# Smaller first pieces of tokens and patch weights, fewer zero products, and context scaling inside PSUM

**Trace summary.** One profiled execution on the slowest core, in us unless ns is written; L12 is line 12 of the kernel. 1 busy time (PEld: TensorE's weight loads), 2 busy tenths in 40 slices (PEclk: granted clock), 3 DMA queues, 4 the chain that ended last, 5 costly groups with the idle time before them and its releaser, 6 DMA issues.

```text
span 249.9 us, 5265 instructions
## 1 busy us (share of the span) xinstructions
PE 244.0 (98%) x2050; PEld 221.1 (88%) x2050; DVE 170.2 (68%) x381; ACT 141.3 (57%) x277; POOL 79.2 (32%) x88
## 2 busy tenths in 40 slices
PE   8999998999999999999999999999999999999995
PEld 7878886999999999788898998999989998899995
DVE  0499989997898769999836899955326533522521
ACT  2449535996689765667964544458445544645400
POOL 3279888031000656771201100002006850800000
PEclk9999999999999999999999999999999999999999
DMA  7996754311021051345610000003100550000011
GB/s 237 367 299 223 249 153 105 70 48 41 0 31 15 3 167 27 104 130 81 174 41 0 4 0 0 3 0 120 52 0 4 166 168 0 3 0 0 0 45 42
DMA packets 26136, 19.81 MB, mean 79 GB/s; under 512 B 13808, under 2 KB 21632, under 8 KB 26112
## 3 DMA queue, kind: packets, MB, share of 16 engines
q1 hardware_dynamic: 26112, 19.48, 26.7%
HBM read 17.64 MB, written 1.05 MB: 75 GB/s over the span
## 4 chain that ended last, share of the span: by engine, by line
PE 88%; DVE 10%; issue 1%; POOL 0%; ACT 0%
PE psum L389 84%; DVE hid_l L936 2%; DVE nk L820 2%; DVE acc L880 1%; DVE nk L886 1%; PE psum L480 1%; DVE bnst L808 1%; PE psum L455 1%; PE psum L451 1%; PE psum L429 1%; DVE acc L961 1%; PE psum L498 1%; DVE nk L878 1%; POOL rstd L723 0%; DVE mv L809 0%
## 5 line engine op out<-in xcount | busy, mean ns | idle before, releaser
L936 DVE TENSOR_TENSOR hid_l<-hid,hid_h 128x512 fp32r<-128x512 f32 (+1 forms) x80 | 53.5, 680 | 46.6 <-ACT hid L671 46.3
L670 ACT ACTIVATE hid_h<-psum,keep_sb 128x512 fp32r<-128x512 f32 (+1 forms) x80 | 48.1, 601 | 64.9 <-PE psum L389 62.7
L389 PE MATMUL psum<-w2h,hid_h 128*128 128x256 f32 x256 | 72.9, 285 | 0.0
L389 PE MATMUL psum<-w2h,hid_l 128*128 128x256 f32 x256 | 72.4, 283 | 0.0
L389 PE MATMUL psum<-w2l,hid_h 128*128 128x256 f32 x256 | 72.4, 283 | 0.0
L389 PE MATMUL psum<-x2t_h,w1h 128*128 128x512 f32 (+1 forms) x160 | 58.0, 362 | 0.2 <-ACT hid L671 0.2
L389 PE MATMUL psum<-x2t_l,w1h 128*128 128x512 f32 (+1 forms) x160 | 56.0, 350 | 0.0
L389 PE MATMUL psum<-x2t_h,w1l 128*128 128x512 f32 (+1 forms) x160 | 55.5, 347 | 0.0
L389 PEld LDWEIGHTS psum<-w2h,hid_h 128*128 128x128 f32 x256 | 48.9, 191 | 2.1
L389 PEld LDWEIGHTS psum<-w2l,hid_h 128*128 128x128 f32 x256 | 48.9, 191 | 1.8
L389 PEld LDWEIGHTS psum<-w2h,hid_l 128*128 128x128 f32 x256 | 48.9, 191 | 0.0
(11 more groups left out here) (95 smaller groups left out, 287.6 us busy)
## 6 DMA issues: line engine op xcount, KB each, us to landing
raw<-w SPq DMA_DIRECT2D x48, 256.0 KB, 2.9
xt<-x_t SPq DMA_DIRECT2D x6, 384.0 KB, 5.1
head_sb<-head_t SPq DMA_DIRECT2D x3, 384.0 KB, 3.6
out<-acc SPq DMA_DIRECT2D x8, 128.0 KB, 2.1
vs<-vt SPq DMA_DIRECT2D x24, 32.0 KB, 2.1
b_sb<-b_rows SPq DMA_DIRECT2D x1, 512.0 KB, 5.9
head_sb<-x_t SPq DMA_DIRECT2D x1, 384.0 KB, 7.4
hid<-first SPq DMA_DIRECT2D x1, 256.0 KB, 4.4
```

Source lines behind the costliest of these rows:

```text
L389: return pe.matmul(o, a, b, start=first, stop=last, skip_group_check=not group)
L670: act.activation(hid_h[:, fc, 0:width], ps, ACT.Relu, bias=b1)
L936: dve.tensor_tensor(hid_l[:, fc, 0:width], hid[:, k % HR, 0:width], hid_h[:, fc, 0:width].bitcast(F32), ALU.subtract).then_inc(hidl_ready, 1)
```

**Old kernel.**

- median of 3 runs: 252.26 us (251.52 to 252.31)
- the profiled execution's own time: 251.75 us
- its span in the profile: 249.9 us
- TensorE matmul busy: 244.0 us, 98% of the span
- VectorE busy: 170.2 us, 68%
- ScalarE busy: 141.3 us, 57%
- GpSimd busy: 79.2 us, 32%
- granted TensorE clock: 1.000
- chain of waits, share of TensorE / VectorE: 88% / 10%

**Task.**

```python
h = einsum('bnf,of->bno', patches(x), W) + b + pos_emb      # 1,024 tokens x 256

# attention on layernorm(h), 16 heads of 16, per image, causal over its 16 tokens
q_c = rms_norm(W_UQ (W_DQ xh));  q = [q_c, W_QR q_c]
k_c, v = split(W_UKV (W_DKV xh));  k = [rms_norm(k_c), W_KR xh]
ctx = softmax(q k^T * HD**-0.5 + causal) v
h = h + W_O ctx

# experts on z = layernorm(h): 256 -> 1024 -> 256, four experts
u = sigmoid(z Wu + bu);  k = clip(ceil(4 u), 1, 4)
y[e] = relu(z W1[e] + b1[e]) W2[e] + b2[e]
h = h + sum over i = 1..4 of where(k >= i, u / i, 0) * y[(s + i - 1) % 4]   # s: place in the sequence
```

**Modification.** The first tokens and patch weights are laid out chunk by chunk and loaded in four pieces, of 2, 2, 1 and 1 chunks, instead of three of 2. The zero products are 6 instead of 8, and use one zeroed tile of 128 columns for both operands, so that half as many columns are zeroed. The tokens of group 4, which reuse the space of the first ones, are written in rows of 128 values instead of 256. In `context` the product of the weighted values and the reciprocal sums is written back to PSUM, and the addition reads it there and `acc` in SBUF, with no copy in `kbuf`. The orders of the engines' steps are the same.

```diff
--- before.py
+++ after.py
@@ -39,7 +39,7 @@
 MASK_FROM = 2
 
 SPREAD_FROM = 2
-WARM = 8
+WARM = 6
 
 
 
@@ -122,8 +122,7 @@
 VALUE = {"wuv": (0, 256), "wo": (256, 256 + HD)}
 VALUE_W = 256 + HD
 
-PIECES = KF // 2
-PIECE_W = 2 * P + 2 * D
+PIECES = ((0, 2), (2, 4), (4, 5), (5, 6))
 
 
 KEEP = {}
@@ -146,7 +145,7 @@
 
         keep_sb = sb("keep_sb", [P, KEEP_W])
         raw = sb("raw", [P, RAW, 512])
-        head_sb = sb("head_sb", [P, PIECES, PIECE_W])
+        head_sb = sb("head_sb", [P, KF, P + D])
         xt = sb("xt", [P, XR - 1, KF, P])
         pos = sb("pos", [P, D])
         wbd = sb("wbd", [P, 4, P])
@@ -209,10 +208,10 @@
             return hid[:, 2, i * P:(i + 1) * P]
 
         def patches_t(g, c):
-            return head_sb[:, c // 2, (c % 2) * P:(c % 2 + 1) * P] if g % XR == 0 else xt[:, g % XR - 1, c, :]
+            return head_sb[:, c, 0:P] if g % XR == 0 else xt[:, g % XR - 1, c, :]
 
         def patch_weights(c):
-            return head_sb[:, c // 2, 2 * P + (c % 2) * D:2 * P + (c % 2 + 1) * D]
+            return head_sb[:, c, P:P + D]
 
         psum = ctx.enter_context(nc.psum_tensor("psum", [P, 8, 512], F32))
         bank = [psum[:, i, :] for i in range(8)]
@@ -236,7 +235,7 @@
 
         ld_keep, ld_late, ld_value, ld_first, ld_b2 = sem("ld_keep"), sem("ld_late"), sem("ld_value"), sem("ld_first"), \
             sem("ld_b2")
-        ld_piece = [sem(f"ld_piece{i}") for i in range(PIECES)]
+        ld_piece = [sem(f"ld_piece{i}") for i in range(len(PIECES))]
         ld_x = [sem(f"ld_x{i}") for i in range(XR)]
         ld_raw = [sem(f"ld_raw{i}") for i in range(RAW)]
         st_out = sem("st_out")
@@ -325,7 +324,7 @@
                 if g % XR:
                     sp.dma_start(xt[:, g % XR - 1, :, :], x[g]).then_inc(ld_x[g % XR], 16)
                 else:
-                    sp.dma_start(head_sb[:, :, 0:2 * P], x[g].rearrange("p (a c) t -> p a (c t)", c=2)).then_inc(ld_x[0], 16)
+                    sp.dma_start(head_sb[:, :, 0:P], x[g]).then_inc(ld_x[0], 16)
 
             def load_w(i):
                 m, q = divmod(i, 4)
@@ -353,8 +352,8 @@
             def load_b2():
                 sp.dma_start(b2_sb[:, :, :].rearrange("p e d -> p (e d)"), b2).then_inc(ld_b2, 16)
 
-            for i in range(PIECES):
-                sp.dma_start(head_sb[:, i, :], head[i]).then_inc(ld_piece[i], 16)
+            for i, (a, b) in enumerate(PIECES):
+                sp.dma_start(head_sb[:, a:b, :], head[:, a:b, :]).then_inc(ld_piece[i], 16)
             late = KEEP["wu"][0]
             sp.dma_start(keep_sb[:, 0:late], keep[:, 0:late]).then_inc(ld_keep, 16)
             sp.dma_start(value_columns(0, VALUE_W), value).then_inc(ld_value, 16)
@@ -408,8 +407,9 @@
                 r.then_inc(setup_pe, 1)
 
             def patch(g, c):
-                if g == 0 and c % 2 == 0:
-                    pe.wait_ge(ld_piece[c // 2], 16)
+                for i, (a, _) in enumerate(PIECES):
+                    if g == 0 and c == a:
+                        pe.wait_ge(ld_piece[i], 16)
                 if c == 0:
                     if g:
                         pe.wait_ge(ld_x[g % XR], 16 * (g // XR + (1 if g % XR else 0)))
@@ -549,7 +549,7 @@
 
             pe.wait_ge(scratch_ready, 1)
             for _ in range(WARM):
-                mm(bank[1][:, 0:P], vt[:, 0, 0, :], vt[:, 0, 1, :], True, True)
+                mm(bank[1][:, 0:P], vt[:, 0, 0, :], vt[:, 0, 0, :], True, True)
             for kind, *at in program(PE_ORDER):
                 if kind == "patch":
                     patch(*at)
@@ -875,9 +875,10 @@
                 dve.wait_ge(ctx_done, g + 1)
                 cx = main_bank(g)[:, 0:H * (HD + 1)].rearrange("p (h d) -> p h d", d=HD + 1)
                 link(dve.reciprocal(rsum[:, gg, :], cx[:, :, HD]))
-                link(dve.tensor_tensor(heads(kbuf[:, gg, :]), cx[:, :, 0:HD],
+
+                link(dve.tensor_tensor(cx[:, :, 0:HD], cx[:, :, 0:HD],
                                        rsum[:, gg, :].unsqueeze(2).to_broadcast([P, H, HD]), ALU.mult))
-                link(dve.tensor_tensor(acc[:, g, :], acc[:, g, :], kbuf[:, gg, :], ALU.add))
+                link(dve.tensor_tensor(heads(acc[:, g, :]), cx[:, :, 0:HD], heads(acc[:, g, :]), ALU.add))
                 stats(g, GROUPS + g).then_inc(stats2_ready, 1)
 
             def logits(g):
@@ -964,7 +965,7 @@
                         r.then_inc(acc_ready, 1)
                 taken[0] = banks_before(n + 1)
 
-            dve.memset(vt[:, 0, :, :], 0.0).then_inc(scratch_ready, 1)
+            dve.memset(vt[:, 0, 0, :], 0.0).then_inc(scratch_ready, 1)
             for kind, *at in program(DVE_ORDER):
                 if kind == "position":
                     setup_position()
@@ -1023,7 +1024,7 @@
     x = x.transpose(0, 2, 4, 6, 1, 3, 5).reshape(GROUPS, KF, P, P)
     x = np.ascontiguousarray(x.transpose(0, 2, 1, 3))
     wtok = np.ascontiguousarray(a["L0_tok_W"].reshape(D, KF, P).transpose(2, 1, 0))
-    head = np.ascontiguousarray(np.concatenate([x[0].reshape(P, PIECES, 2 * P), wtok.reshape(P, PIECES, 2 * D)], axis=2).transpose(1, 0, 2))
+    head = np.ascontiguousarray(np.concatenate([x[0], wtok], axis=2))
     at = {k[len("L0_attn_"):]: v for k, v in a.items() if k.startswith("L0_attn_")}
 
     def chunks(w):
```

**After the run.** Run time stayed within half a per cent, down by 0.22%.

The changed kernel took 251.35 us (median of 22 runs, 250.86 to 251.89) beside 252.01 us of the kernel before (22 runs): a ratio of 0.9978, with a 95% interval of 0.9969 to 0.9986, so about 0.55 us (0.35 to 0.78 us) less; the two medians themselves lie 0.66 us apart. The profiled execution has a span of 249.4 us, against 249.9 us before.

What follows compares the result with a forecast made beforehand. TensorE, busy for 98% of the span, was taken to set the time. From 252.26 us, 0.7 us for the context and 0.0 us for the start gave about 251.5 us, range 250.5 to 252.5.

Steps and rivals of the forecast that it cites:

- 0.7 us from the context: Context step: reading PSUM shortens VectorE's addition, counted as 0.7 us, between TensorE's 0.54 us wait and VectorE's 1.03 us.
- nothing from the start: Kernel start: patch products begin about 0.9 us earlier, but setup products still wait for ScalarE's constants copy; 0.0 us.
- the 1.03 us less on VectorE bring 0.7 us on TensorE: Context step: addition falls from 1.45 to 0.42 us; TensorE's transposes and projection hang on that chain, so 0.7 us.
- the collision is in every execution: Context step: the profiled addition's 1.45 us beside GpSimd's subtraction, against 0.42 us, was used for the 1.03 us saving.
- The feared loss: Start: constants 0.4 us later, patch products at slow pace, VectorE saving becoming another wait; about 253.1 us, slower chance 0.12.
- scaling inside PSUM costs the same: Context step: the scaling written back in PSUM was taken at the same length as before.

**Why the forecast time was right, and which of its steps were not.**

The forecast was 251.5 us, 0.7 us from the context and nothing from the start; measured were 251.35 us and a ratio of 0.9978 (0.9969 to 0.9986), about 0.55 us less. The direction held, and the sum lies within the interval. But the context change timed alone gave 0.40 us (0.10 to 0.73 us) where its term was 0.7 us, so that the sum came as near as it did may in part be luck.

**The main cause of the measured gain is VectorE's addition in the context step of group 1.** In the profile before, it took 1.45 us beside two GpSimd subtractions; reading PSUM it takes 0.42 us beside the same subtractions. This shortens the way between TensorE's projections (the products with the `wbd` weights) of groups 2 and 3 from 5.23 to 4.46 us, by 0.77 us, and from there on all eleven traced executions take the same 209.3 us. The changed kernel's own trace would not show this alone: its subtractions began 1.30 us ahead of the addition, and at 1.29 us the kernel before had no collision either. But with only this one group read from PSUM they began 1.50 us ahead, as in the profile before, and with all eight read from PSUM and the old start 1.67 us; the addition took 0.42 us in both, and 4.46 us lay between the projections. That GpSimd's company is the cause, and not the operand as such, is shown from its own side. With the context left alone and one idle GpSimd copy of 0.29 us put in, the addition of two SBUF tensors took 0.42 us in the one execution traced, and again 4.46 us lay between the projections; with one of the two subtractions moved away it took 0.42 us too, and 4.62 us lay between them. The Trainium skill states it so in "SBUF — State Buffer", section "Who interferes with whom": a VectorE instruction with two SBUF inputs contends with a GpSimd instruction that reads SBUF, and whichever starts first holds the other up. These traces agree in both orders: 1.45 us for 0.42 us where the second subtraction had just begun, and 2.83 us for 2.69 us for GpSimd's pair where VectorE got in ahead of the second one (0.14 us more, less than the 0.42 us of the whole addition).

**The forecast that the 1.03 us less on VectorE bring 0.7 us on TensorE** was right where the collision happens (0.77 us). The missing 0.26 us are mostly a wait of 0.21 us for the next addition that the projection of group 3 needs.

**The step of this term that does not hold is that the collision is in every execution.** It was read from one profile as a fixed cost. The kernel before had it in two of its three traced executions (1.45 and 1.49 us) and not in the third (0.42 us, span 249.2 us instead of 249.9 and 249.7 us). The difference is whether GpSimd's second subtraction begins a little before or a little after the addition; in the execution without the collision GpSimd had waited 0.16 us for a weight load. Where the collision is absent, there is nothing for the change to take away. How often the collision comes is not known from so few traces; the two traces of the changed start with the old context both had it (1.47 and 1.46 us).

**Why the context change alone timed at 0.40 us and not at 0.7 us** (ratio 0.9984, 0.9971 to 0.9996) has two candidates, and the runs do not decide between them. One is that the kernel before is without the collision in a part of its executions. The other is a loss in some executions of the changed context: six of its twelve had a mean granted clock of 0.999 instead of 1.000 and took 251.75 us on average, the other six 251.20 us. Against the 251.91 us of the kernel before at 1.000 these six are 0.71 us faster, which is the forecast term, and with group 1 alone in PSUM the same choice gives 0.74 us. But this choice was made after the fact, in the whole change the five of 22 executions at 0.999 are only 0.17 us longer, and none was traced. Nor does every trace come back in the times: moving the one GpSimd subtraction away gained 0.61 us between the projections and 0.08 us in the timed runs (0.48 us less to 0.33 us more).

**The forecast that the start brings nothing, because the setup products wait for the copy of the constants,** held in the profile that it was read from, where the patch products and that copy ended together. It is no rule: in eight traced executions with the old start (8 zero products) the patch products took 2.85 to 3.73 us, and in four of them the setup products began 0.2 to 0.8 us after the copy's end, because the patch products were still running (at the worst, a copy that ended at 7.63 us and setup products at 8.42 us); that is some 0.2 us on average over the eight. In three executions with the new start the setup products followed the copy within 0.06 us, at 7.35 to 7.42 us. So the step left out an expected gain of about 0.2 us at the setup products. Not all of an earlier start arrives, though: the setup products began at 8.00 us on average in the eight and at 7.38 us in the three, 0.62 us earlier, but the projection of group 2 only at 35.57 us and 35.34 us, which lies within the spread of the eight (35.16 to 35.94 us). One place where it is lost is another meeting of VectorE and GpSimd. In all three executions with the new start, and in the profile before, a small VectorE product of two SBUF tensors at 12.7 to 13.4 us ran beside GpSimd's first two weight casts, which begin when a weight load has landed, and was some 0.3 us longer (0.46 to 0.50 us for 0.17 us, or 0.56 us for 0.29 us). With it, 27.8 us or more lay between the setup products and the projection of group 2; in the seven executions without it, 27.5 us. Timed alone, the new start had a ratio of 0.9997 (0.998 to 1.0014). A gain of the start up to some 0.5 us is thus possible and not shown; the two halves timed alone, 0.40 and 0.08 us, come near the 0.55 us of the whole.

**The feared loss, that a fourth issue lands the constants later and the earlier patch products run at the slow pace of the zero products,** did not come. Its price, 253.1 us, was not worked out from rows. The constants were taken up at 6.70 us instead of 6.85 us, and with three pieces instead of four at 6.74 us; the patch products took 2.93 to 3.04 us with the new start, for 2.85 us in the profile before. The position rows, late in the profile of the changed kernel (8.14 us), were used at 7.33 us in another execution of the same start: this looks like one execution's landing times and not like a cost of the change.

**The forecast that scaling inside PSUM costs the same** was right: 0.433 us for 0.424 us, eight times.

**What to carry to other kernels.**

A long instance in a group of equal instructions (here one of 1.45 us among eight with a median of 0.42 us) can be a cost of neighbours: ask which engine runs beside it, and whether that lies there in every execution or only in the one profiled, before the whole of it is put into a sum. With one operand moved from SBUF to PSUM the addition took 0.42 us wherever it fell in GpSimd's subtractions (1.30, 1.50 and 1.67 us behind their start), where a shift of GpSimd only helps as long as the timing stays as it is. At a start that hangs on loads, a step that ends just in time in one profile may be the late one in the next. And a trace that gains between two points is not yet a gain in time: the timed runs of the same kernel have to show it.

**What the runs showed of the hardware.**

Two things were not expected. A tiny shift on GpSimd decides between 0.42 and 1.45 us for a VectorE addition with two SBUF inputs: subtractions that began 1.48 to 1.51 us ahead of it made it 1.45 to 1.49 us long in four executions, and those that began 1.29 or 1.27 us ahead cost it nothing in two.

The pace of TensorE's first products differs between executions of equal starts: with 8 zero products the twelve patch matmuls took 2.85 us in one and 3.73 us in another, with the granted clock shown as 1.00 in both. In the slower one their weight loads still took about 335 ns between 4.5 and 6 us, and 225 ns on average behind that; in the changed kernel they took 190 ns in the same stretch:

```profile
L389 PEld LDWEIGHTS psum<-head_sb 128*128 128x128 f32 x4 | 1.2, 335 | 0.2
```

```profile
L388 PEld LDWEIGHTS psum<-head_sb 128*128 128x128 f32 x8 | 1.4, 190 | 0.3 <-DMA head_sb<-head_t 0.2
```

These are rows of the groups of instructions from 4.5 to 6 us (count, busy us, mean ns of one, idle before): the first of the kernel before with one GpSimd step moved, the second of the changed kernel. Whether fewer zero products, or the short wait for the first piece behind them, make the patch products of the new start so even (2.93 to 3.04 us in three executions) was not tried apart.
